# Joined attention, split read-back and a three-part second layer norm in a two-layer graph and expert kernel

**Profiler page.** How to read it: one execution, slowest core, us unless ns; L and a number is a source line. 1 busy time by engine, 2 the same in 40 slices (tenths; PEclk the granted TensorE clock), 3 DMA queues, 4 the chain that set the end, 5 groups by cost and what they waited for, 6 DMA issues and landing times.

```text
span 1725.3 us, 25646 instructions
## 1 busy us (share of the span) xinstructions
PE 1510.7 (88%) x6393; PEld 794.5 (46%) x6394; DVE 929.5 (54%) x2807; ACT 313.8 (18%) x623; POOL 475.7 (28%) x328
## 2 busy tenths in 40 slices
PE   3889999999985972999799719999999999999993
PEld 1334445754444642547354314555555555555551
DVE  7574434132344556532865675666666666666662
ACT  2231211010000221100112402222222222222220
POOL 0000000000000440000611144555555555555553
PEclk9989899999995995998899859999999999999997
DMA  7000000200014436001023206788787998997776
GB/s 242 1 1 1 1 24 27 73 37 13 0 56 172 160 111 219 32 0 45 1 88 123 63 19 148 190 241 233 199 254 177 266 326 252 286 296 196 198 203 102
DMA packets 141570, 218.80 MB, mean 127 GB/s; under 512 B 11507, under 2 KB 81994, under 8 KB 141163
## 3 DMA queue, kind: packets, MB, share of 16 engines
q1 hardware_dynamic: 113084, 148.67, 26.4%
q0 software_dynamic: 28432, 69.42, 18.5%
HBM read 178.40 MB, written 45.83 MB: 130 GB/s over the span
## 4 chain that ended last, share of the span: by engine, by line
PE 84%; DVE 7%; issue 3%; DMA 2%; SPq 1%; ACT 1%; DVEq 1%; POOL 0%; POOLq 0%; ACTq 0%
PE ps L1836 24%; PE ps L1751 14%; PE ps L1852 12%; PE ps L1678 8%; PE ps L1820 3%; PE ps L1972 3%; PE ps L1924 2%; PE ps L1762 2%; PE ps L1844 2%; PE ps L1926 2%; PE ps L1811 2%; DMA W<-in_wq 1%; PE ps L1723 1%; PE ps L1709 1%; DVE H L1294 1%
## 5 line engine op out<-in xcount | busy, mean ns | idle before, releaser
L1836 PE MATMUL ps<-AT,T 128*128 x872 | 394.6, 595 | 1.0 <-ACT T L778 0.9
L1836 PEld LDWEIGHTS ps<-AT,T 128*128 128x128 f32 x872 | 158.0, 191 | 159.3 <-issue 159.3
L1852 PE MATMUL ps<-AT,T 128*128 x432 | 203.3, 593 | 0.0
L1047 DVE TENSOR_TENSOR T<-W 125x1280 bf16<-125x1280 bf16 x113 | 168.4, 1490 | 0.0
L1751 PE MATMUL ps<-W,XNT 128*125 128x512 f32 x320 | 139.5, 592 | 0.6 <-DVE XNT L1491 0.6
L677 POOL DMA_INDIRECT out<-T,W x54 | 87.0, 1611 | 145.8 <-DVE T L1084 135.8
L677 POOL DMA_INDIRECT layer_norm_rows<-T,W x54 | 85.6, 1586 | 128.6 <-DVE T L1084 121.5
L1293 DVE TENSOR_SCALAR H<-H,X 125x125 f16<-125x125 f16 x207 | 52.5, 254 | 103.4 <-PE ps L1972 95.6
L689 POOL CAST H<-cols 125x80 bf16<-125x80 f32 x1 | 0.3, 318 | 387.9 <-PE ps L1678 387.9
L647 POOL DMA_INDIRECT T<-layer_norm_rows,W x56 | 97.5, 1741 | 31.1 <-issue 16.1
L1678 PE MATMUL ps<-AT,T 125*128 125x350 f16 (+3 forms) x560 | 92.4, 323 | 13.4 <-issue 12.7
(11 more groups left out here) (359 smaller groups left out, 2141.0 us busy)
## 6 DMA issues: line engine op xcount, KB each, us to landing
AT<-in_w SPq DMA_DIRECT2D x192, 512.0 KB, 6.2
W<-in_w1e SPq DMA_DIRECT2D x8, 512.0 KB, 4.5
W<-in_w2e SPq DMA_DIRECT2D x8, 512.0 KB, 5.7
X<-in_x SPq DMA_DIRECT2D x10, 250.0 KB
layer_norm_rows<-XN SPq DMA_DIRECT2D x10, 250.0 KB
XN<-expert_rows SPq DMA_DIRECT2D x10, 250.0 KB
layer_norm_rows<-in_zeros_d SPq DMA_DIRECT2D x9, 256.0 KB, 5.6
T<-in_x SPq DMA_DIRECT2D x10, 224.0 KB
```

The source lines that it names most:

```text
L1047: V.tensor_tensor(m.hot[j], m.iota128.rearrange("p (a s) -> p a s", a=1).to_broadcast([NP, NT, SB]), m.shifted[j].rearrange("p (t a) -> p ...
L1836: last = mm(p, xt_[j][:, k * 128:(k + 1) * 128], weights(e, k * m.width, m.width), start=(m.gated and k == 0), stop=(k == KD - 1))
L1852: last = mm(psum[B_Y[j]][:, :], htb[j][:, c * 128:(c + 1) * 128], weights(e, KD * m.width + c * D, D), start=(c == 0), stop=(c == 1))
```

**Starting point.**

| | before |
|---|---|
| time, median of 3 runs | 1735.6 us (1733.2 to 1735.83) |
| profiled execution: time, span | 1727.19 us, 1725.3 us |
| TensorE busy | 1510.7 us (88%) |
| VectorE busy | 929.5 us (54%) |
| ScalarE busy | 313.8 us (18%) |
| GpSimd busy | 475.7 us (28%) |
| chain that ended last | TensorE 84%, VectorE 7%, issue 3%, DMA 2% |

**Reference program.**

```python
x = x + _L0_ffn_ref(_layernorm(x), ...)            # experts of layer 0
xn = _layernorm(x, axis=-1)
# graph part: norm = dinv[src] * dinv[dst], with loops
h = segment_sum(norm[:, None] * (xn @ W)[src], dst) + b + (t_emb @ Wt + bt)
# linear attention, 8 heads of 64
q, k = elu(xn @ Wq + bq) + 1, elu(xn @ Wk + bk) + 1
v = xn @ Wv + bv
kv = einsum('bhnd,bhnm->bhdm', k, v)
normalizer = clip(einsum('bhnd,bhd->bhn', q, k.sum(axis=2)), 1e-06, None)
out = einsum('bhnd,bhdm->bhnm', q, kv) / normalizer[..., None]
out = out @ Wo + bo
x = x + h + (layernorm(xn + out) * gamma + beta)
x = x + _L1_ffn_ref(_layernorm(x), ...)            # 64 experts, top 8
```

**Modification.**

- The first layer's experts end, and the query weights come into `T2` and `SM` by two transfers issued behind the expert loop's weights. Each read-back tile comes by two transfers of 112 and 13 rows. Key, value, time and output weights are issued next; the zero fill of `xf0_d` and two biases follow the last q product.
- Add, statistics, root and normalization go by column parts of 4, 4 and 2 tiles (`TC`); the rows are written by ScalarE (`centre`) where VectorE wrote them (`normalize`). A part's transposes and q products follow each other.
- The degree's root and the diagonal of the edge counts are made in layer 0, behind its second graph product.
- `vr` holds a column of ones beside each 128 values, so that one product of 129 columns gives kv and the key sums.
- `z16` lies in `XNT` and is made after the last v product, ahead of kv's read-out.
- The 12 attention products go. q is divided by the normalizer in place, kv (masked to its heads) is transposed once, and `kv @ Wo` is made by 4 products (`joint`); the output product takes q and the joined weights.

```diff
+TC = [(c0 // NP, (c0 + cn) // NP) for c0, cn in CH]
 # plan_products
+    for c, (t0, t1) in enumerate(TC):
+        for t in range(t0, t1):
+            pr.add(("turn", 2, t), "act")
+        for o in range(KD):
             pr.add(("q", o, c), "dve")
...
+    for j in range(KD * NC):
+        pr.add(("norm", *divmod(j, NC)), "dve")
+        pr.add(("agg2", *divmod(j, NC)), "act")
+        if j == 1:
+            pr.add(("kvt",), "dve")
+        elif 2 <= j < 2 + KD:
+            pr.add(("joint", j - 2), "act")
...
 # SyncE
             experts_loop(m0)
+            for i in range(2):
+                sp.dma_start(wq_pairs[i], wview(wq1)[:, 2 * i:2 * i + 2, :]).then_inc(L["wq1"], 16)
             sp.wait_ge(m0_done, 1)
             for t in range(NT):
-                sp.dma_start(XN[0:NP, t, :], y0_d[t * NP:(t + 1) * NP, :]).then_inc(x_in[t], 16)
+                for r0_, rn in ((0, 112), (112, NP - 112)):
+                    sp.dma_start(XN[r0_:r0_ + rn, t, :], y0_d[t * NP + r0_:t * NP + r0_ + rn, :]).then_inc(x_in[t], 16)
+            sp.dma_start(w4[2], wview(wk1)).then_inc(L["wk1"], 16)
+            sp.dma_start(w4[3], wview(wv1)).then_inc(L["wv1"], 16)
...
 # ScalarE
+            for t0, t1 in TC:
+                roots(t0, t1)
+                centred()
+                for t in range(t0, t1):
+                    centre(XN, X, t, xn_ready)
+                if t1 < NT:
+                    for t in range(t0, t1):
+                        turned_tile(2, t)
             for j in range(KD * NC):
+                if j == KD:
+                    for t in range(*TC[-1]):
+                        turned_tile(2, t)
+                o, (c0, cn) = j % KD, CH[j // KD]
...
-            act.wait_ge(product_done, pr.done(("kv", KD - 1)))
+            act.wait_ge(product_done, pr.done(("v", NT - 1)))
             act.wait_ge(stage, S_Z)
...
 # VectorE
+            for t0, t1 in TC:
+                for t in range(t0, t1):
+                    dve.wait_ge(x_in[t], 80)
+                    summed[t] = mark(V.tensor_tensor(X[0:NP, t, :], X[0:NP, t, :], XN[0:NP, t, :], ALU.add))
+                    if t > t0:
+                        dve.wait_ge(dstep, summed[t - 1])
+                        stats(X[0:NP], t - 1)
+                dve.wait_ge(dstep, summed[t1 - 1])
+                stats(X[0:NP], t1 - 1)
+                finish_part(t0, t1)
...
+            for t in range(NT):
+                dve.wait_ge(z_ready, t + 1)
+                V.scalar_tensor_tensor(out=z16[1][t], in0=XN[0:NP, t, :], scalar=cnts[:, t:t + 1],
+                                       in1=z16[0][t], op0=ALU.mult, op1=ALU.subtract).then_inc(z_rest, 1)
             dve.wait_ge(L["same"], 16)
...
+                V.tensor_tensor(qc[:, k, c0:c0 + cn], qc[:, k, c0:c0 + cn], b, ALU.mult).then_inc(scaled_ready, 1)
+                if j == 1:
+                    p = take(dve, ("kvt",))
+                    V.tensor_copy(kvb, p[:, :].rearrange("p (k m) -> p k m", k=KD)).then_inc(dve_used, 1)
...
 # TensorE
-                    mm(p[:, 0:128], kr[:, t, k * 128:(k + 1) * 128], vr[:, t, k * 128:(k + 1) * 128],
-                       start=(t == 0), stop=(t == NT - 1))
-                for t in range(NT):
-                    last = mm(p[:, 128:129], kr[:, t, k * 128:(k + 1) * 128], ones[0:NP, :],
-                              start=(t == 0), stop=(t == NT - 1))
+                    last = mm(p[:, 0:129], kr[:, t, k * 128:(k + 1) * 128], vr[:, t, k, :], start=(t == 0),
+                              stop=(t == NT - 1))
...
-                    mm(bank(("attn", k, c))[:, 0:cn], kvb[:, k, :], qc[:, k, c0:c0 + cn], start=True, stop=True
-                       ).then_inc(product_done, 1)
...
+                    mm(bank(("joint", j - 2))[:, :], kvb[:, j - 2, :], w4[1][:, j - 2, :], start=True, stop=True
                        ).then_inc(product_done, 1)
...
-                    tile_product(("out", t), [(otc, w4[1])])
+                    tile_product(("out", t), [(qc, w4[1])])
```

More of the change, by code:

```diff
@@ L198, in plan_products @@
         pr.add((what,), "dve")
-    turn(2)
-    for o in range(KD):
-        for c in range(NC):
+    for c, (t0, t1) in enumerate(TC):
+        for t in range(t0, t1):
+            pr.add(("turn", 2, t), "act")
+        for o in range(KD):
             pr.add(("q", o, c), "dve")
@@ L248, in gps_kernel @@
         T2 = sb("T2", [128, NT * D])
-        H1 = sb("H1", [128, NT * D])
+        H1 = sb("H1", [128, NT * KD * 129])
         WW = sb("W", [128, 4 * KD * D])
@@ L324, in gps_kernel @@
         glob = [small[:, 112:116], small[:, 116:120]]
-        sx = small[0:8, 120:132]
-        tops, top, hscale, hback, toprow = (small[:, 132:148], small[:, 148:149], small[:, 149:150],
-                                            small[:, 150:151], small[0:1, 151:152])
+        sx = small[0:8, 120:128]
+        tops, top, hscale, hback, toprow = (small[:, 128:144], small[:, 10:11], small[:, 11:12],
+                                            small[:, 12:13], small[0:1, 13:14])
         ctxr, globr = prob[:, 0:D], prob[:, D:2 * D]
@@ L355, in gps_kernel @@
         z_rest = sem("z_rest")
+        scaled_ready = sem("scaled_ready")
         dstep = sem("dstep")
@@ L448, in gps_kernel @@
         wt2 = T2[:, 0:1024].rearrange("p (k o) -> p k o", k=2)
+        wq_pairs = [v.rearrange("p (k o) -> p k o", k=2) for v in (T2[:, 4096:5120], SM[:, 0:1024])]
         tones = T2[:, 1024:1024 + 250].rearrange("p (k n) -> p k n", k=2)
@@ L451, in gps_kernel @@
         btmp = T2[0:NP, 1536:2048]
-        kr, vr, qc = xraw, h1r, t1c
-        z16, aggc = x16, H1[:, 0:KD * N].rearrange("p (k n) -> p k n", k=KD)
-        otc = XNT
+        kr, qc = xraw, t1c
+        aggc = H1[:, 0:KD * N].rearrange("p (k n) -> p k n", k=KD)
+        zflat = XNT[0:NP, :, :].rearrange("p k n -> p (k n)").bitcast(F16)
+        zspare = W[3][0:NP, 1664:1920].bitcast(F16)
+        z16 = [[zflat[:, i * D:(i + 1) * D] for i in range(NT)],
+               [zflat[:, i * D:(i + 1) * D] for i in range(NT, 2 * NT - 1)] + [zspare]]
+        x16_tiles = [[half[:, t, :] for t in range(NT)] for half in x16]
+        hid16_tiles = [[half[:, t, :] for t in range(NT)] for half in hid16]
         yr = XN[0:NP]
@@ L582, in _ @@
             experts_loop(m0)
+            for i in range(2):
+                sp.dma_start(wq_pairs[i], wview(wq1)[:, 2 * i:2 * i + 2, :]).then_inc(L["wq1"], 16)
             sp.wait_ge(m0_done, 1)
             for t in range(NT):
-                sp.dma_start(XN[0:NP, t, :], y0_d[t * NP:(t + 1) * NP, :]).then_inc(x_in[t], 16)
+                for r0_, rn in ((0, 112), (112, NP - 112)):
+                    sp.dma_start(XN[r0_:r0_ + rn, t, :], y0_d[t * NP + r0_:t * NP + r0_ + rn, :]).then_inc(x_in[t], 16)
+            sp.dma_start(w4[2], wview(wk1)).then_inc(L["wk1"], 16)
+            sp.dma_start(w4[3], wview(wv1)).then_inc(L["wv1"], 16)
             sp.dma_start(wt2, wview(wt)).then_inc(L["wt"], 16)
+            sp.dma_start(btmp, brow(bt)).then_inc(L["btb"], 16)
+            sp.dma_start(bvb, brow(bv1)).then_inc(L["bv"], 16)
+            sp.dma_start(w4[1], wview(wo1)).then_inc(L["wo"], 16)
+            sp.wait_ge(product_done, pr.done(("q", KD - 1, NC - 1)))
+            sp.dma_start(gcnb, brow(bg)).then_inc(L["bgb"], 16)
+            sp.dma_start(bkb, brow(bk1)).then_inc(L["bk"], 16)
             for r0_ in range(0, N, SB):
@@ L615, in _ @@
                 expert(m1, slice(s_, s_ + 1), s_)
+            sp.wait_ge(product_done, pr.done(("out", NT - 1)))
+            sp.dma_start(before_m, before_d).then_inc(L["before"], 16)
             def store_rows(to, rows, t):
@@ L757, in _, with roots, centred @@
         def _(act):
-            def roots(ln, t0=0, t1=NT):
-                act.wait_ge(var_ready, ln + 1)
+            root_no, centre_no = [0], [0]
+            def roots(t0=0, t1=NT):
+                root_no[0] += 1
+                act.wait_ge(var_ready, root_no[0])
                 nc.scalar.activation(nv[:, 1, t0:t1], nv[:, 0, t0:t1], ACT.Sqrt).then_inc(std_ready, 1)
+            def centred():
+                centre_no[0] += 1
+                act.wait_ge(centre_ready, centre_no[0])
             def centre(to, rows, t, done):
@@ L830, in hidden_cols @@
                                      ).then_inc(act_used, 1)
-            roots(0)
-            act.wait_ge(centre_ready, 1)
+            roots()
+            centred()
             for t in range(NT):
@@ L888, in _ @@
                     nc.scalar.activation(aggc[:, k, c0:c0 + cn], p[:, 0:cn], ACT.Copy, scale=1 / XSCALE).then_inc(act_used, 1)
+                    if 2 <= k * NC + c < 2 + KD:
+                        o = k * NC + c - 2
+                        p = take(act, ("joint", o))
+                        nc.scalar.activation(w4[1][:, o, :], p[:, :], ACT.Copy).then_inc(act_used, 1)
             def gates(b):
@@ L903, in _ @@
             for b, (t0, t1) in enumerate(TB):
-                roots(4 + 2 * b, t0, t1)
```

(140 more changed lines are left out.)

38 lines of the change are left out of this document (13 added, 25 removed).

**Estimate beforehand.** TensorE was taken to set the end between the expert loops. Savings of 13 us (front), 22 us (kv to first graph piece) and 3 us (graph stage) sum to 38 us, giving 1698 us, range 1687 to 1713.

**Outcome.** Change in run time: -2.7%.

| | before | after |
|---|---|---|
| time, median | 1734.4 us (1727.16 to 1735.83, 4 runs) | 1686.11 us (1685.47 to 1686.79, 4 runs) |
| profiled execution: time, span | 1727.19 us, 1725.3 us | 1686.79 us, 1684.9 us |
| TensorE busy | 1510.7 us (88%) | 1497.9 us (89%) |
| VectorE busy | 929.5 us (54%) | 924.0 us (55%) |
| ScalarE busy | 313.8 us (18%) | 323.5 us (19%) |

The ratio is 0.9731, 95% interval 0.9697 to 0.9766: faster by 2.7%, 48 us between the medians. The profiled spans differ by 40.4 us only: in this execution after, the first read-back was issued 5.1 us later than in the one before. The stretch ahead of it wanders from run to run; in the eight profiled executions of this study it ends between 640.11 and 650.84 us. So stages are timed here from that first read-back issue.

What follows compares the result with a forecast made beforehand.

Steps and rivals of the forecast that it cites:

- the front: From the read-back's first issue to the first q product: q starts 23 us sooner, 10 us taken off, 13 us kept.
- the stretch between kv and the graph product: First kv product to first graph piece: key-sum products go, splitting runs beside kv; of 26.4 us, 22 us kept.
- the graph product: Graph stage: attention products (8.8 and 2.3 us) go, transposes and four joint products take about 5.5 us; 3 us remain.
- The lock between engines: At q, the three-part order makes engines wait for each other: about 15 us per part, 45 us in all, if strongest.
- The move of the diagonal work into layer 0: In layer 0, the diagonal work runs beside products with VectorE to spare: claimed to change nothing.
- The rival: At q, the three-part order locks engines; 45 us of waits eat all gains, time 1743 us; slower given 0.03.

**Why the forecast held in direction and missed in size.**

The measured time is 1686.1 us, and 1698 us with a range from 1687 to 1713 us had been forecast: the direction was right, the saving too small. The forecast had put 13 us on the front, 22 us on the stretch between kv and the graph product, and 3 us on the graph product; the traces show 15.3, 27.65 and 3.5 us.

**The main cause** is the stretch from the first kv product to the first graph piece, 40.2 us before and 12.55 us after. Before, three things ran one behind the other there: kv with its key-sum products (24.6 us), kv's read-out, and the float16 split (14.77 us on VectorE). After, kv is 9.2 us, and the split runs beside it. Runs confirm both halves: with only the split put back behind kv the stretch was 24.9 us, with only the key sums put back into products of their own 21.7 us. Of the 27.65 us the order accounts for 12.3 us, GpSimd's part in the split included; the remaining 15.3 us are what kv got shorter, 24.6 - 9.2 = 15.4 us. That second share comes from a subtraction: with the key sums put back alone the loss was 9.1 us, as kv took 19.65 us there and not 24.6 us.

**The step that failed is the sizing of this stretch.** The forecast kept 22 us of 11.6 us of key sums and 14.77 us of splitting. It took the durations of the trace before as fixed properties of the work, and two of them were not. The term that missed most is the split: in the chain after, it takes 6.6 us, kv's read-out behind it 5.0 us and the first normalizer 0.9 us, 12.6 us in all. kv ends at 791.41 us, ahead of the last read-out; with the 13.0 us left to it by the forecast it would have ended near 795.2 us (an estimate from its start) and set the time in place of the split, so both had to shrink.
- *kv.* It counted the key-sum products' 11.6 us and nothing else. Before, the granted clock fell to 0.50 to 0.60 of 2.4 GHz within kv, while the engine was alternating ten 128-column products with ten of one column. With one product of 129 columns it stayed at 1.00, and the rest of kv took 9.2 us where it had taken 24.6 - 11.6 = 13.0 us; kv took 9.20 us in each of the six kernels that have this product. With the sums put back, kv took 19.65 us and the clock fell only in the last of four groups. Its first three groups, at a granted clock of 0.96 to 1.00, took 13.42 us, so four would take 17.9 us (an estimate): of the 15.4 us, about 8.7 us are the sums and about 6.7 us the clock. Why the clock fell is open.
- *The split.* It was booked as 14.77 us of VectorE work that would set when the graph pieces begin. After, it took 6.7 us. GpSimd adds a bias to the same rows as soon as they are split and the bias has landed; after, GpSimd had the bias at 788.73 us, when VectorE was done. With nothing changed but the bias loaded ahead of 1 MB of graph weights, GpSimd began 3.7 us after the first kv product and not 6.5 us after it: the VectorE instruction went from 0.65 to 1.7 us once GpSimd was running, into the same buffer, and the first graph piece came 4.8 us later. This part of the gain hangs on the arrival of one 250 KB load. The Trainium skill, "GPSIMD Engine Reference", section "Key points", says that GpSimd shares its SBUF interfaces with VectorE, with contention for VectorE instructions with two SBUF inputs or in a two-port mode; the trace agrees for the split, which has two SBUF inputs. kv's read-out beside GpSimd is less clear: its product of a PSUM and an SBUF input took 0.28 us, and its second instruction, which scales one SBUF input by a factor from PSUM, 1.10 to 1.18 us where it had taken 0.28 us in the kernel before. With the key sums put back that second instruction took 1.24 and 1.04 us beside GpSimd in the first two read-outs and 0.28 and 0.30 us beside it in the last two. In which mode it ran, no run here shows.

**The front held.** The first q product was forecast 23 us sooner and came 24.2 us sooner; 10 us were to be given back where the three parts of q wait for each other and for their extra transposes, and 8.9 us were. The lock between engines is where it was looked for: VectorE waited 13.76 us for ScalarE's third root, which stood behind the second part's transposes, and TensorE waited 3.1 us for a bank, as its waits show (us in total, times, longest):

```profile
PE ps L2080 <- DVE T L1490: 3.1, 1, 3.1
```

What carries the front is the pace of the read-back together with the three parts, and each covers for part of the other. At the end of q the split transfers were worth 3.9 us with three parts and 13.3 us with one, the three parts 7.7 us with split transfers and 17.1 us with whole tiles, by one profiled execution each; two executions with the front of the change differed by up to 3.1 us there. What the early query weights bring beside these two was not tried; before, they landed just ahead of the first q product at 684.61 us, as the chain before shows:

```profile
666.77 17.80 DMA W<-in_wq
```

Whole tiles of 125 rows came 2.15 us apart before (nine steps from the first add at 648.86 us to the last at 668.24 us), at a DMA share near a third while they moved alone. The last add in VectorE's timeline before:

```profile
668.24 0.69 DVE L1402 TENSOR_TENSOR X<-X,XN 125x512 f32<-125x512 f32 x1 [0.72 <-DMA XN<-expert_rows]
```

The window of the kernel before while the tiles came (granted clock, DMA share and GB/s are the last three columns):

```profile
650.00:660.00 10.00, 0.00 (x0) 0.00 (x0) 5.88 (x10) 0.00 (x0) 0.00 (x0) 0.50 0.34 129
```

The same of the kernel after:

```profile
655.00:660.00 5.00, 0.00 (x0) 0.00 (x0) 4.52 (x16) 0.21 (x1) 0.00 (x0) 0.50 0.97 278
```

The Trainium skill, "DMA: Bandwidth & Descriptors", section "Why a DMA increments its semaphore by 16 and not by 1", says that a transfer uses the largest number of engines up to 16 that divides the slowest dimension of both of its sides. By that rule 125 rows use 5 of 16 and 112 rows all 16; the traces agree, with a share of 0.34 for whole tiles and 0.97 for split ones. The next load after the split tiles was issued at 658.42 us, and from 653 to 658 us, with the read-back alone, the share was 0.93.

**The graph product** gave 3.5 us where 3 us were forecast: in the chains of waits the attention products inside this stage took 7.1 us before, the four joint products and the transposes 3.9 us after. TensorE's groups after put these at 4.7 us of busy time (mean ns behind the busy time):

```profile
L2121 PE MATMUL ps<-W 128*128 128x512 f32 x8 | 4.1, 593 | 0.0
...
L2115 PE MATMUL ps<-ident,W 128*128 128x128 f32 x4 | 0.6, 272 | 0.0
```

The move of the diagonal work into layer 0 cost nothing that shows: the 240 product records behind it ran for 103.28 us in both traces. The rival, a kernel slowed to 1743 us by the three-part order, did not come about: the wait cost 4.8 us once (681.19 to 686.02 us, with a transpose in it), not 15 us in each part.

**What to carry to other kernels.**

Before a duration is moved to another place in a sum, look at what ran beside it and at the granted clock in its rows: here 14.77 us were 6.7 us without GpSimd, and 13.0 us of products were 9.2 us at full clock. An elementwise step that a product needs can hide behind an earlier product if its buffers allow. A helper engine's work on the same rows can cost VectorE's critical steps more than half their speed (0.65 against 1.7 us here), so look at when it starts; here kv's read-out still runs beside GpSimd, and TensorE waits 2.4 us for it (holding GpSimd back was not tried). Look at the DMA share while a chain waits for a transfer: here tiles of 125 rows moved at a third of it, and as 112 rows and a rest at more than 0.9.

**What the runs showed of the hardware.**

- A VectorE instruction with two SBUF inputs of 125 by 512 took 0.65 us alone and 1.7 us beside a GpSimd add, within one run (the output bias loaded ahead of the graph weights). GpSimd paid as well: its adds had a median of 1.71 us beside the split in the kernel before and of 1.27 us in the kernel after, where the split was over.
- The granted clock of TensorE fell from 1.00 to 0.50 in the middle of a stretch in which the engine was busy throughout, with half of its products one column wide (1.00, 0.60 and 0.50 in three successive windows of 5 us); where in the stretch it fell differed between kernels (after one group in the kernel before, in the fourth with the key sums put back). What decides it was not tried.
- In the seven profiled executions that share their code up to the read-back, that point came anywhere from 640.1 to 650.8 us, a spread larger than most of the effects measured here. The granted clock goes with it: from 550 to 600 us it was 0.79 to 0.84 in the four that reached the point at 649.3 us or later and 0.89 to 0.92 in the three that reached it by 643.1 us.
